# A causal attention block and two windowed-attention transformer layers: all stages rebuilt, the filler matmuls spread evenly between the attention's steps

**Trace summary.** The page is one execution under the profiler, slowest core; times in us unless marked ns, Lnnn a source line. Parts: engine busy times, 40 slices in busy tenths (PEclk is TensorE's granted clock), DMA queues, the critical chain, the costliest instruction groups (busy, mean ns, idle before and its releaser), DMA issues.

```text
span 4326.8 us, 37290 instructions; the slowest of 8 cores (4312.6 to 4326.8 us)
## 1 busy us (share of the span) xinstructions
PE 3114.2 (72%) x11488; PEld 1079.2 (25%) x11488; DVE 1455.2 (34%) x3019; ACT 1030.9 (24%) x1433; POOL 333.6 (8%) x433
## 2 busy tenths in 40 slices
PE   4766676676626677888689699566788885985896
PEld 2312121121102222222134244222222221431342
DVE  2322322112124444444531421244444445224313
ACT  0042425435402212333111110112233321211111
POOL 0000000000003210000010010123000000200110
PEclk9957677777757765555699799777555556986897
DMA  5200000000050010000163041200100010622333
GB/s 123 39 0 0 0 0 0 1 0 1 0 126 12 8 25 1 1 1 1 27 84 49 0 69 25 49 20 0 25 1 1 1 27 13 98 49 51 54 54 63
DMA packets 52812, 119.16 MB, mean 28 GB/s; under 512 B 5884, under 2 KB 6140, under 8 KB 50576
## 3 DMA queue, kind: packets, MB, share of 16 engines
q0 software_dynamic: 43120, 82.93, 13.1%
q1 hardware_dynamic: 9504, 33.85, 2.8%
HBM read 174.07 MB, written 16.78 MB: 44 GB/s over the span
## 4 chain that ended last, share of the span: by engine, by line
PE 62%; DVE 13%; ACT 11%; issue 9%; DMA 3%; DVEq 1%; POOL 0%; ACTq 0%; another core or an unknown queue 0%; POOLq 0%
PE PS L1003 7%; PE PS L1017 7%; PE PS L1005 7%; PE PS L802 4%; PE PS L591 4%; PE PS L785 4%; ACT AR L412 3%; PE PS L748 3%; PE PS L789 3%; PE PS L356 3%; PE PS L468 2%; PE PS L381 2%; ACT AR L218 2%; DMA AR<-fqkv 2%; PE PS L625 2%
## 5 line engine op out<-in xcount | busy, mean ns | idle before, releaser
L1003 PE MATMUL PS<-AR 128*128 128x512 bf16 (+1 forms) x1408 | 543.3, 386 | 46.4 <-DVE AR L986 46.4
L1005 PE MATMUL PS<-AR 128*128 128x512 bf16 (+1 forms) x1408 | 542.9, 386 | 0.0
L845 ACT ACTIVATE AR<-PS 128x512 bf16<-128x512 f32 x448 | 243.2, 594 | 676.2 <-PE PS L789 676.2
L412 ACT ACTIVATE AR<-PS 128x1024 bf16<-128x1024 f32 x320 | 310.1, 1021 | 325.5 <-PE PS L356 204.2
L1017 PE MATMUL PS<-AR 128*128 128x512 bf16 (+1 forms) x1408 | 324.9, 386 | 10.9 <-DVE AR L1047 7.6
L356 PE MATMUL PS<-AR 64*128 64x512 bf16 x640 | 201.9, 495 | 135.7 <-ACT AR L412 86.1
L1047 DVE SCALAR_TENSOR_TENSOR AR<-PS,FBIA,AR 128x512 bf16<-128x512 f32 (+1 forms) x176 | 132.0, 750 | 478.7 <-ACT AR L1032 478.7
L591 PE MATMUL PS<-AR 128*128 128x512 bf16 x512 | 170.1, 502 | 118.0 <-DMA AR<-fqkv 100.1
L218 ACT ACTIVATE AR<-AR 128x512 bf16<-128x512 bf16 x128 | 80.5, 629 | 708.8 <-DVE AR L951 271.9
L802 PE MATMUL PS<-AR 128*65 128x512 bf16 x448 | 238.9, 631 | 11.2 <-DVE AR L873 11.2
L1032 ACT ACTIVATE AR<-PS,FBIA 128x512 bf16<-128x512 f32 (+1 forms) x176 | 120.9, 687 | 526.4 <-PE PS L1005 526.4
(11 more groups left out here) (125 smaller groups left out, 3277.6 us busy)
## 6 DMA issues: line engine op xcount, KB each, us to landing
AR<-fw1p POOLq DMA_DIRECT2D x176, 256.0 KB, 5.4
AR<-fw POOLq DMA_DIRECT2D x42, 256.0 KB, 7.4
XT<-xt SPq DMA_DIRECT2D x8, 1024.0 KB, 30.7
xin_spill<-XT SPq DMA_DIRECT2D x8, 1024.0 KB, 22.5
AR<-rot SPq DMA_DIRECT2D x16, 512.0 KB, 9.6
XT<-xin_spill POOLq DMA_DIRECT2D x32, 256.0 KB, 5.0
out_xt<-XT SPq DMA_DIRECT2D x32, 256.0 KB, 3.6
AR<-fqkv POOLq DMA_DIRECT2D x16, 384.0 KB, 24.0
```

The source lines that it names most:

```text
L412: act.activation(out=e.ptA(side * 2 + p % 2), in_=bank(e, 2 * side, 0, 1024), func=AF.Exp).then_inc(*g.done("p_exp", tc, hp, p, side))
L845: act.activation(out=e.ptF(tj % 2)[:, side * 512:(side + 1) * 512], in_=bank(e, 2 + side), func=AF.Exp).then_inc(*g.done("fp_exp", l, w, h ...
L1003: pe.matmul(out=bank(e, ch, 0, 512, 0, hcs), lhsT=e.w1(c % 3, 0)[:, dc * 128:dc * 128 + hcs], rhs=e.h2n(dc)[:, ch * 512:(ch + 1) * 512], s ...
L1005: i = pe.matmul(out=bank(e, 2 + ch, 0, 512, 0, hcs), lhsT=e.w1(c % 3, 1)[:, dc * 128:dc * 128 + hcs], rhs=e.h2n(dc)[:, ch * 512:(ch + 1) * ...
```

**Timings so far.**

- time, median of 3 runs: 4356.79 us (4321.04 to 4433.24)
- the profiled execution: its own time: 4328.35 us
- its span on the slowest core: 4326.8 us (cores 4312.6 to 4326.8)
- TensorE busy: 3114.2 us (72%), 11488 matmuls
- VectorE busy: 1455.2 us (34%)
- ScalarE busy: 1030.9 us (24%)
- GpSimd busy: 333.6 us (8%)
- mean granted TensorE clock: 0.725 to 0.73 of full speed on all cores
- chain that ended last: TensorE 62%, VectorE 13%, ScalarE 11%, issue 9%, DMA 3%

**Task.**

```python
# x: (8, 2048, 1024)
x = layernorm(x + causal_attention(x, Wq, Wkv, Wo))      # 16 heads of 64, softmax over all keys <= query
y = x
for l in range(2):
    h = shift_token(y)                                   # features 512.. come from the token before
    q, k, v = split(h @ wqkv[l])                         # 8 heads of 64
    q, k = rotary_xpos(l2norm(q) * qs[l], l2norm(k) * ks[l])
    # a query sees itself and the 512 keys before it; logits are q.k * 8
    y = y + softmax(mask(8 * q @ k.T)) @ v @ wo[l]
    h = layernorm(shift_token(y)) * ln_g[l] + ln_b[l]
    a, g = split(h @ w1[l] + b1[l])                      # 1024 -> 2 * 2730
    y = y + (a * gelu(g)) @ w2[l] + b2[l]                # 2730 -> 1024
out = layernorm(x + y)
```

**Modification.** Every stage's code is replaced; the matmuls' shapes and the products computed stay, with these differences.

- Start: all eight K groups of the first 512 tokens run side by side in eight banks, one contraction chunk at a time as it lands; the results are read by ScalarE and VectorE in turn.
- Causal attention: one key tile a step for both heads of a pair, score columns ahead of the diagonal left out, two score buffers, one exp of two heads, the product two steps later. The product is turned round: the probabilities are the 128x128 stationary operand and V with its ones (65 columns) moves, so a step has 8 matmuls of 65 columns; the result is divided by a per-partition denominator and transposed by DMA. Q of the next block, Wo and the layer norm sums of the last one are "fills" (`groups`), handed out between the steps by `-(-left // (nj - j))`, and not as a row ahead of the pair's first product.
- Projection: q and k columns come permuted so that the rotation is four VectorE operations on two banks; GpSimd adds, VectorE multiplies by the norm, and eight small DMAs a step put the result in place.
- Windowed attention: the scores are computed once, queries on partitions; VectorE takes the maximum of two heads at once, ScalarE's exp takes it as its bias and accumulates the denominator; a DMA transposes the probabilities (128x1280 bf16 a unit) and the product follows four units later. There are 64 units a layer. fwo and the layer norm sums of the last window run between the units.
- MLP: three pairs of banks in rotation; layer norm work for the second half and for the output runs beside the w1 and w2 matmuls. The last w1 tiles of both halves (42 columns each) are merged.
- Layer norm sums: two matmuls with 64 output partitions each into halves of one bank, in place of two with one output row; mean and rstd come out spread over partitions.

```diff
-def pe_headpair(pe, e, tc, hp):
-    g = e.g
-    npair = 2 * tc + 2
-    pe_scores(pe, e, tc, hp, 0)
-    for p in range(1, npair):
-        pe_scores(pe, e, tc, hp, p)
-        pe_pv(pe, e, tc, hp, p - 1, 0)
-        pe_pv(pe, e, tc, hp, p - 1, 1)
...
+GROUPS = [
+    [("Q", h) for h in range(8)],
+    [("Q", 0)] + [("Q", h, h - 1) for h in range(1, 7)] + [("Q", 7, 6, 7)],
+    [("SQ", 0)] + [("Q", h, h - 1) for h in range(1, 7)] + [("Q", 7, 6, 7)],
+    [("S",), ("W", 0, 1), ("W", 2, 3), ("W", 4, 5), ("W", 6, 7), ("",), ("S",), ("",)],
+]
...
+def groups(tc, hp):
+    kinds, *f = GROUPS[tc][hp]
+    out = []
+    if "S" in kinds:
+        out.append(("s", tc - 2 if hp == 0 else tc - 1))
+    if "Q" in kinds:
+        out.append(("q", f.pop(0)))
+    return out + [("w", x) for x in f]
...
+def pe_fill_a(pe, e, tc, hp):
+    for what, f in groups(tc, hp):
+        at = 6 + e.fills % 2
+        e.fills += 1
+        before = e.fill_freed[at]
+        pe.wait_ge(*g.on(*before))
+        if what == "q":
+            if f == 0:
+                pe.wait_ge(*(g.on("xload1", 4) if tc == 0 else g.on("xload0", 5 + tc)))
+            for dc in range(DC):
+                i = pe.matmul(out=bank(e, at), lhsT=wA(e, 0, dc, f * 128, 128), rhs=xb(e, int(tc == 0), dc),
+                              start=(dc == 0), stop=(dc == DC - 1))
+                if dc == DC - 1:
+                    i.then_inc(*g.done("q_mm", tc + 1, f))
+                if dc % 2 == 1:
+                    yield
+            freed = ("q_out", tc + 1, f)
+        elif what == "w":
+            if f == 0:
+                pe.wait_ge(*g.on("oT_in", tc - 1, 3))
+            if f == 0 and tc == 1:
+                pe.wait_ge(*g.on("wo"))
+            for ic in range(8):
+                i = pe.matmul(out=bank(e, at), lhsT=wA(e, 1, ic, f * 128, 128), rhs=oTA(e, ic),
+                              start=(ic == 0), stop=(ic == 7))
+                if ic == 7:
+                    i.then_inc(*g.done("wo_mm", tc - 1, f))
+                if ic % 2 == 1:
+                    yield
+            freed = ("wo_x", tc - 1, f)
+        else:
+            for dc in range(DC):
+                pe_stat(pe, e, ("A", f), dc, *ln_a_bufs(e, dc), at)
+                if dc % 2 == 1:
+                    yield
+            freed = ("ln_var", "A", f)
+        e.fill_freed[at] = freed
+        e.fill_at[freed] = at
...
+def pe_scores(pe, e, tc, n, hp, j):
+    c0 = max(0, j - 4 * tc) * 128
+    if n > 1:
+        pe.wait_ge(*g.on("p_exp", n - 2))
+    else:
+        pe.wait_ge(*g.on("pg_out0", 64 + 2 * n))
+        pe.wait_ge(*g.on("pg_out1", 65 + 2 * n))
+    if j == 0:
+        if tc == 0:
+            pe.wait_ge(*g.on("pg_out%d" % (hp % 2), 64 + hp))
+        else:
+            pe.wait_ge(*g.on("q_out", tc, hp))
+    for side in range(2):
+        i = pe.matmul(out=bank(e, 2 * (n % 2) + side, c0, 512),
+                      lhsT=kT(e, hp, j * 128, 128, side * 64, side * 64 + 64),
+                      rhs=qA(e, tc, hp, c0, 512 - c0, side * 64, side * 64 + 64), start=True, stop=True)
+    i.then_inc(*g.done("s_mm", n))
...
+def pe_pv(pe, e, tc, n, hp, j):
+    r = max(0, j - 4 * tc)
+    pe.wait_ge(*g.on("p_exp", n))
+    if j >= 4 * tc:
+        pe.wait_ge(*g.on("p_tri", n))
+    if n == 0:
+        pe.wait_ge(*g.on("pg_out0", 68))
+        pe.wait_ge(*g.on("pg_out1", 69))
+    elif j == 0:
+        pe.wait_ge(*g.on("o_out", *((tc, hp - 1) if hp > 0 else (tc - 1, 7))))
+    for side in range(2):
+        for qt in range(r, 4):
+            i = pe.matmul(out=bank(e, 4 + side, qt * 65, qt * 65 + 65), lhsT=pA(e, n, side, qt * 128, 128),
+                          rhs=vA(e, j, 2 * hp + side), start=(j == 0 and qt == 0), stop=(j == 4 * tc + qt),
+                          skip_group_check=True)
+    i.then_inc(*g.done("pv_mm", n))
...
+def pe_attn_a(pe, e, tc):
+    nj = 4 * tc + 4
+    for n, hp, j in steps(tc):
+        pe_scores(pe, e, tc, n, hp, j)
+        if j == 0:
+            fill = pe_fill_a(pe, e, tc, hp)
+            left = 4 * len(groups(tc, hp))
+        if len(e.late) == 2:
+            pe_pv(pe, e, *e.late.pop(0))
+        e.late.append((tc, n, hp, j))
+        for _ in range(-(-left // (nj - j))):
+            next(fill, None)
+            left -= 1
+        if j == nj - 1:
+            for _ in fill:
+                pass
+    if tc == NCH - 1:
+        for item in e.late:
+            pe_pv(pe, e, *item)
...
+def act_attn_a(act, e, tc):
+    for k, (n, hp, j) in enumerate(steps(tc)):
+        c0 = max(0, j - 4 * tc) * 128
+        act.wait_ge(*g.on("s_mm", n))
+        if n > 2:
+            act.wait_ge(*g.on("pv_mm", n - 3))
+        act.activation(out=pA2(e, n, c0, 512), in_=pair(e, 2 * (n % 2), c0, 512), func=AF.Exp).then_inc(
...
+def dve_o(dve, e, tc, hp):
+    dve.wait_ge(*g.on("pv_mm", step_no(tc, hp, 4 * tc + 3)))
+    den = pair(e, 4, 0, 260).rearrange("p s (q c) -> p s q c", q=4)[:, :, :, 64:65]
+    dve.tensor_scalar(out=fp(e, A_RD, 8).rearrange("p (s q c) -> p s q c", s=2, q=4), in0=den,
+                      scalar1=e.EPSR, scalar2=None, op0=ALU.add).then_inc(*g.done("o_den", tc, hp))
+    dve.wait_ge(*g.on("o_den", tc, hp))
+    dve.reciprocal(out=fp(e, A_RD + 32, 8), in_=fp(e, A_RD, 8)).then_inc(*g.done("o_rden", tc, hp))
+    dve.wait_ge(*g.on("o_rden", tc, hp))
+    if hp == 0 and tc > 0:
+        dve.wait_ge(*g.on("oT_in", tc - 1, 3))
+    num = pair(e, 4, 0, 260).rearrange("p s (q c) -> p s q c", q=4)[:, :, :, 0:64]
+    out = bf(e, A_ON, 4096).rearrange("p (q c) -> p q c", q=4)[:, :, hp * 128:(hp + 1) * 128].rearrange(
+        "p q (s d) -> p s q d", s=2)
+    rden = fp(e, A_RD + 32, 8).rearrange("p (s q c) -> p s q c", s=2, q=4).to_broadcast([128, 2, 4, 64])
+    dve.tensor_tensor(out=out, in0=num, in1=rden, op=ALU.mult).then_inc(*g.done("o_out", tc, hp))
...
+def pe_start(pe, e):
+    pe.wait_ge(*g.on("cst", 1))
+    for dc in range(DC):
+        pe.wait_ge(*g.on("wk%d" % dc))
+        pe.wait_ge(*g.on("xb0%d" % dc))
+        for f in range(8):
+            i = pe.matmul(out=bank(e, f), lhsT=wA(e, 0, dc, f * 128, 128), rhs=xb(e, 0, dc),
+                          start=(dc == 0), stop=(dc == DC - 1))
+            if dc == DC - 1:
+                i.then_inc(*g.done("pg_mm", f))
+    for n, (tc, f) in enumerate(KORDER):
+        if tc == 0:
+            continue
+        if f == 0:
+            pe.wait_ge(*g.on("xload%d" % (tc % 2), tc))
+        pe.wait_ge(*g.on("pg_out%d" % (n % 2), n - 8))
+        for dc in range(DC):
+            i = pe.matmul(out=bank(e, n % 8), lhsT=wA(e, 0, dc, f * 128, 128), rhs=xb(e, tc % 2, dc),
+                          start=(dc == 0), stop=(dc == DC - 1))
+        i.then_inc(*g.done("pg_mm", n))
...
-def pe_max(pe, e, l, w, hp):
...
-def pe_win_scores(pe, e, l, w, hp, tj):
...
+def pe_unit(pe, e, l, n, ti, hp):
+    k = nkeys(ti)
+    t0 = max(ti - 4, 0) * 128
+    if n > 1:
+        pe.wait_ge(*g.on("fp_exp", l, n - 2, 1))
+    def mask(side, c0, what, start):
+        pe.matmul(out=scores_at(e, n, side, k, c0, c0 + 128), lhsT=e.IDENT, rhs=what, start=start,
+                  stop=False, skip_group_check=True)
+    def scores(side, c0, c1):
+        rows = (side * 64, side * 64 + 64)
+        return pe.matmul(out=scores_at(e, n, side, k, c0, c1), lhsT=qF(e, hp, ti * 128, 128, *rows),
+                         rhs=kF(e, hp, t0 + c0, c1 - c0, *rows), start=False, stop=True,
+                         skip_group_check=True)
+    if k == 640:
+        mask(0, 0, e.OLD, True)
+        mask(0, 512, e.NEW, True)
+        mask(1, 0, e.OLD, False)
+        mask(1, 512, e.NEW, True)
+        scores(0, 512, 640).then_inc(*g.done("sc_a", l, n))
+        scores(0, 0, 512)
+        scores(1, 128, 640)
+        pe.wait_ge(*g.on("sc_a", l, n))
+        scores(1, 0, 128).then_inc(*g.done("sc_mm", l, n))
+    else:
+        mask(0, k - 128, e.NEW, True)
+        mask(1, k - 128, e.NEW, True)
+        scores(0, 0, k)
+        scores(1, 0, k).then_inc(*g.done("sc_mm", l, n))
...
+def pe_unit_pv(pe, e, l, n, ti, hp):
+    nb = nkeys(ti) // 128
+    pe.wait_ge(*g.on("pt%d" % (n % 3), l, n))
+    if hp == 0 and ti > 0:
+        pe.wait_ge(*g.on("fo_out", l, ti - 1))
+    for side in range(2):
+        h = 2 * hp + side
+        for b in range(nb):
+            i = pe.matmul(out=bank(e, 6, h * 64, h * 64 + 64),
+                          lhsT=ptbuf(e, n, 1280)[:, (side * nb + b) * 128:(side * nb + b + 1) * 128],
+                          rhs=vF(e, ti - nb + 1 + b, h, 64), start=(h == 0 and b == 0), stop=(b == nb - 1),
+                          skip_group_check=True)
+    i.then_inc(*g.done("fpv_mm", l, n))
...
+def pe_attn_f(pe, e, l):
+    for before in e.ring.freed:
+        pe.wait_ge(*g.on(*before))
+    pe.wait_ge(*g.on("qk_ln", l, 3, 3))
+    for n in (14, 15):
+        pe.wait_ge(*g.on("moved%d" % (n % 2), l, n))
+    freed = ("ln_var", "B", 3) if l == 0 else None
+    late = []
+    for n, ti, hp in UNITS:
```

(159 more changed lines are left out.)

1946 lines of the change are left out of this document (979 added, 967 removed).

**Predicted.** TensorE was taken to bound the kernel, through its waits and clock: 1930 us of work at full clock plus additions for what isn't dense at full clock made 2365 us, forecast as 2400 us, range 2150 to 2720.

**Effect.** Run time went down by 44.9%.

The changed kernel takes 2385.93 us (median of 9 runs, lowest 2380.16), the kernel before 4325.56 us (median of the 10 runs beside it). The ratio is 0.551, 95% interval 0.550 to 0.553. The profiled execution took 2383.84 us.

What follows compares the result with a forecast made beforehand.

Steps and rivals of the forecast that it cites:

- Work at full clock, 1930 us: TensorE's matmuls and fills of the whole changed kernel, summed as if always at 2.4 GHz: 1930 us.
- the term of the products: Causal and windowed attention: 2176 and 1120 turned products, each priced as a 98 ns weight load, 320 us in all.
- causal scores: Causal attention: TensorE's score matmuls at full clock were put at 116 us.
- window scores and masks: Windowed attention: TensorE's score and mask matmuls at full clock were put at 105 us.
- norm sums: Layer norms: TensorE's sum matmuls at full clock were put at 55 us.
- full matmuls: Whole kernel: about 6,200 matmuls of 512 columns at 215 ns each, 1335 us.
- Lost time, 435 us: Additions for what isn't dense at full clock: first weights, causal attention, windowed attention, projection and tails, 435 us.
- the last Wo with the first projection: Projection: taken as bound by VectorE, five operations near 750 ns a step, adding 25 us a layer.
- the clock was guessed at 0.8: Causal attention: 400 us of work at a clock near 0.8, adding 100 us.
- 240 us a layer: Windowed attention: 150 us of work a layer plus 90 us because the clock may stay near 0.5.
- the maximum, 1.65 us: Windowed attention: VectorE's maximum of 1280 columns takes about 1.65 us a unit, against 2.4 us of matmuls and fills.
- the way to 4380 us: Windowed attention: 128 units each waiting some 19 us for their DMA transpose would end near 4380 us; slower given 0.02.

**Why the prediction was right in its time, and where two of its steps were wrong.**

The forecast was 2400 us and the time 2386 us, but that was luck in part: two errors of 200 to 250 us each cancelled in it, too much work and too little lost time.

**Main cause.** From 4327 to 2382 us of span, TensorE's idle time fell by about 730 us, the time lost to a low clock by about 635 us, and its work, counted at 2.4 GHz, by about 580 us (counted matmul by matmul, the last two are 611 and 603 us). So some 70% of the gain is waits and clock. That is read from the rows of the profiles; runs bear it out for causal attention, 568 of the 1945 us. There the stretch from the first to the last scores went from 939 to 371 us; with three kinds of wait put back (filler matmuls in a row ahead of each pair's first product, scores waiting for the exp just before, a wait at each pair's end), and the instructions kept, it went back to 748 us and the kernel to 2752 us. Idle and clock losses were then 311 and 170 us, beside the 326 and 166 us of the kernel before. So waits and the clock that falls with them are enough to cost what they cost before; but the waits put back are not those of the kernel before one for one (235 us for exps where it had 114, 50 us at the pairs' ends where it had 117), and the 377 us are no exact share of the 568. The 191 us that did not come back are put down to the cheaper work: columns ahead of the diagonal, mask matmuls, the norm of each pair by matmul, and a cheaper product (127.2 us busy instead of 213.6); these were not undone one by one.

Two score buffers were tried from both sides. Alone, put into the kernel before (one key tile a step for both heads, the product two steps later), they took 148 us off; taken away in effect from the kernel after, by making scores wait for the exp just before, they cost 158 us. In the kernel before the clock had no part in it (0.73 to 0.74 in the stretch): 89 us were idle time, and 50 us came from the two heads' scores, which now start together and run side by side.

More than in causal attention, 720 us, was gained in the two stretches from windowed attention to the MLP, by the rows 327 us of clock, 323 us of work and 70 us of idle: 1690 matmuls became 1137 as the scores are computed once. That split was read from the rows and not put to a run, and neither were the 657 us of the other four stretches, of which the rows put 395 us down to idle.

**Even distances.** They are the smallest part: with the fillers alone in a row ahead of each pair's first product the kernel took 2420 and 2425 us, 1.5% more than with them spread (on a chip on which the kernel before took up to 0.5% longer). Scores two exps ahead were worth 158 us, the overlap of the pairs' ends 88 us.

**Work at full clock, 1930 us: too much.** The stretches' rows give about 1690 us, and counted matmul by matmul it is 1731 us. The step that failed is the term of the products: 3296 turned products were priced at the length of a weight load, 98 ns, 320 us in all. They came to 121 us: at the granted clock of 1.00 the next one starts a median 30 ns after the last, at 0.50 it is 53 to 54 ns, while their weight loads still last 97 ns each in the trace (median). A new load starts every 30 ns, so the loads overlap one another and their length is no pace. A group of eight takes 0.26 us until the next matmul starts.

The Trainium skill, in "TensorE: Matmul & The Clock Gate", section "Back-to-back issue gap", says that the spacing is set by weight load and matmul together, pipelined, and gives about 81 ns for 128 columns. No run here has a stream of that form at full clock; for 65 columns the measured 30 ns agree with the pipelining, and the load, 97 ns long, does not show in the spacing. The products are the whole of the 200 us by which the work was overrated. The other terms missed by less and cancelled: causal scores 96 us instead of 116 (the two heads' run side by side), window scores and masks 77 instead of 105, norm sums 38 instead of 55, full matmuls 1399 instead of 1335.

**Lost time, 435 us: too little.** The rows give 690 us, 480 idle and 210 clock. The steps that failed, 216 of the 255 us, are windowed attention, 161 and 174 us lost instead of 90 each, and the last Wo with the first projection, 86 us instead of 25, of which 24 us are a wait for the projection's weights. In causal attention the sum of the losses was about right, 85 us instead of 100, but its parts were not: the clock was guessed at 0.8 (from 0.83 in the 100 us of the kernel before that had it highest; the stage's mean was 0.73) and was 0.92, with TensorE busy 84% of the stretch, and 60 us of idle time were missing. The stage took 371 us, not 500, because its work was 286 us by the rows and not 400.

**Windowed attention: size right by luck, reason wrong.** 240 us a layer were forecast, 150 of work and 90 for the clock; 244 and 255 us were measured, with 83 and 81 us of work by the rows. The forecast had TensorE busy all the time, at a low clock because few of its matmuls are 128 rows by 512 columns (it says near 0.5, which on 150 us would be 150 us more and not 90). It is busy 136 of 244 us and waits for the rest. The forecast set the maximum, 1.65 us, beside 2.4 us of matmuls, and so hid it; but a unit's maximum takes VectorE 1.49 us and stands between scores and exp. With the maximum left out the two stretches fell to 183 and 187 us and the clock rose by itself from 0.61 to 0.68, with the forms of the matmuls unchanged. Whether the maximum costs by its place between scores and exp or by holding up VectorE's other work, that run does not tell. In the kernel before, the same stage had TensorE 75% busy at 0.53; whether the narrow forms there kept the clock low was not tried.

**What stayed, and what could have gone wrong.** The MLP's dense matmuls stayed at 215 ns, as forecast. The transposes by DMA, the way to 4380 us, land a median 3.0 us after issue, and the products waited 14.3 us for them in all 128 units. The slack for them was reckoned from six buffers as 13 us; it is less, as the exps write to three buffers and each waits for the transpose three units back, some 11 us at 3.8 us a unit. ScalarE waited 0.6 us for that.

The 128x1280 transpose that no row of before priced, a median from issue to landing over all transposes of the kernel after:

```profile
AR<-AR SPq DMA_TRANSPOSE x176, 3.0
```

**The clock.** Its two levels, 1.2 and 2.4 GHz, show in the lengths of one matmul: a causal score matmul of 512 columns takes 386 ns as a rule at a granted clock of 1.00 and 580 to 606 ns at 0.50. Of those, 15% are slow in the kernel after (median 386 ns), 52% in the one before (580 ns), and 74% with all three waits put back (579 ns). The Trainium skill's page "TensorE: Matmul & The Clock Gate", section "What's actually happening", says the same, 1.2 GHz idle and 2.4 GHz busy; by that rule the trace agrees. A wait so costs more than its own length: the 31 waits at the pairs' ends cost 46 us of idle and 49 us of slower matmuls.

**What to carry to other kernels.**

Cut each stage of a profile in idle, clock and work (length less busy, busy times one less the clock, busy times the clock) before pricing a rebuild: the first two were 70% of this gain, and short waits that each look harmless were priced twice, once as idle and again as clock. Take the pace of a stream of small matmuls from the distance of their starts, not from the length of a weight load, and not from busy time over count either, which has the passage of each group's last one in it (58 ns instead of 30). When a sum lands on the measured time, still compare it stage by stage; here causal attention was overrated by 130 us and all the rest together underrated by about as much.

**What the runs showed of the hardware that was not expected.**

- A stream of matmuls with 128x128 weights, new ones each, and 64 or 65 columns has its starts a median 30 ns apart at a granted clock of 1.00 and 53 to 54 ns at 0.50, though each weight load lasts 97 ns or more.
- Two matmuls of 64 rows whose operands lie on different partitions (0 to 63 and 64 to 127), as the scores of a pair's two heads, start 4 ns apart and take 0.39 us together at full clock, where one takes 386 ns. With two score buffers in the kernel before, 302 of 320 pairs start so instead of 187, and the scores are busy 50 us less.
- Losses by waiting do not add up: three causes cost 37, 158 and 88 us alone and 366 us together, as the clock of the stretch fell from 0.92 to 0.61, lower than with any one (0.87, 0.78, 0.80).
- Five kernels with the same causal matmuls have busy times of 311, 333, 365, 360 and 437 us; times their clocks (0.92, 0.87, 0.78, 0.80, 0.61) that is 286, 290, 285, 288 and 266 us. The product is steady but for the last, where waits are 42% of the stretch; counted matmul by matmul that one is 267 us too. A part of each matmul's passage does not double at the lower clock (580 to 606 ns instead of 386), which may be why; it was not tried.
